# One edge stream of split f32r rows, two dense groups, sums in parts between gate blocks

**Trace summary.** One profiled execution on the slowest core, in us unless ns is written; L12 is line 12 of the kernel. 1 busy time (PEld: TensorE's weight loads), 2 busy tenths in 40 slices (PEclk: granted clock), 3 DMA queues, 4 the chain that ended last, 5 costly groups with the idle time before them and its releaser, 6 DMA issues.

```text
span 2818.8 us, 31563 instructions
## 1 busy us (share of the span) xinstructions
PE 1874.5 (66%) x7122; PEld 1404.0 (50%) x7123; DVE 627.4 (22%) x1236; ACT 333.4 (12%) x650; POOL 1505.5 (53%) x1774
## 2 busy tenths in 40 slices
PE   3736684857576757568568668568655765675678
PEld 0324262534445646457457457346534654554457
DVE  7411422323231211112012112112111211121112
ACT  0000020101010101001001112001101110111013
POOL 5776447364545474555654544654565547446640
PEclk9767696778778877789679789679778877887789
DMA  4333113121212232232222222322232223222220
GB/s 155 89 95 92 57 57 89 45 85 52 76 54 87 73 103 75 76 87 86 83 85 84 72 71 67 90 74 70 75 89 74 74 60 97 67 70 83 86 67 15
DMA packets 103600, 217.34 MB, mean 77 GB/s; under 512 B 37253, under 2 KB 56760, under 8 KB 103480
## 3 DMA queue, kind: packets, MB, share of 16 engines
q0 software_dynamic: 67392, 184.11, 22.4%
q10 hardware_dynamic: 32984, 25.63, 3.1%
q1 hardware_dynamic: 3202, 7.33, 0.7%
HBM read 210.58 MB, written 6.40 MB: 77 GB/s over the span
## 4 chain that ended last, share of the span: by engine, by line
PE 47%; another core or an unknown queue 26%; issue 17%; DVEq 4%; DVE 4%; ACT 1%; ACTq 0%; DMA 0%; SPq 0%
PE ps_blk L396 18%; PE ps_agg L339 16%; PE ps_y L405 3%; PE ps_blk L381 3%; PE ps_blk L383 3%; PE ps_win L320 2%; DVEq L694 1%; DVE hot_key L682 1%; DVEq L678 1%; DVE onehot L694 1%; PE ps_win L329 1%; PE ps_tr L320 1%; DVEq L690 0%; PE ps_tr L369 0%
## 5 line engine op out<-in xcount | busy, mean ns | idle before, releaser
L285 POOL DMA_INDIRECT rows<-in_x,idx x1404 | 1417.2, 1009 | 1171.6 <-issue 1098.1
L339 PE MATMUL ps_agg<-rows,onehot 128*125 x2760 | 784.4, 443 | 605.5 <-DVE onehot L694 419.3
L339 PEld LDWEIGHTS ps_agg<-rows,onehot 128*125 128x125 f32 x2760 | 580.0, 218 | 805.9 <-issue 704.6
L396 PE MATMUL ps_blk<-h_t,wih_sb 128*128 128x250 f32 x2400 | 581.1, 403 | 194.1 <-issue 115.4
L396 PEld LDWEIGHTS ps_blk<-h_t,wih_sb 128*128 128x128 f32 x2400 | 491.1, 206 | 283.7 <-issue 128.4
L694 DVE SCALAR_TENSOR_TENSOR onehot<-iota_f,tile_first,dst_f 128x500 f32 x345 | 255.4, 740 | 1276.3 <-remote 727.0
L702 DVE TENSOR_TENSOR tanh_g<-sig_i,tanh_g 128x250 f32<-128x250 f32 x100 | 42.0, 420 | 651.6 <-ACT tanh_g L507 516.2
L486 ACT ACTIVATE agg_n<-ps_agg 125x512 f32<-125x512 f32 x24 | 14.3, 597 | 1200.1 <-PE ps_agg L361 516.5
L320 PE MATMUL ps_win<-hot_key,hot_lo 128*128 x248 | 113.6, 610 | 38.5 <-DVE hot_key L682 29.2
L271 POOL COPY idx<-src_sb 128x4 int32 x352 | 81.9, 233 | 65.0 <-issue 62.8
L682 DVE TENSOR_TENSOR hot_key<-iota_h,rel 128x1960 f16 x92 | 107.8, 1171 | 0.8 <-issue 0.8
(11 more groups left out here) (106 smaller groups left out, 645.4 us busy)
## 6 DMA issues: line engine op xcount, KB each, us to landing
rows<-in_x,idx POOLq DMA_INDIRECT x1404
hot_key<-in_xb ACTq DMA_DIRECT2D x7, 896.0 KB
x_t<-in_xT ACTq DMA_DIRECT2D x50, 125.0 KB
x_n<-in_x ACTq DMA_DIRECT2D x50, 125.0 KB
out<-y ACTq DMA_DIRECT2D x50, 125.0 KB
wih_sb<-in_w_ihT SPq DMA_DIRECT2D x1, 2048.0 KB
wih_sb<-in_w_ihT SPq DMA_DIRECT2D x1, 1024.0 KB
src_sb<-in_srcT SPq DMA_DIRECT2D x1, 786.0 KB, 6.7
```

Source lines behind the costliest of these rows:

```text
L285: g.indirect_dma_start(rows[:, k * QC + j, :], None, x, bass.IndirectOffsetOnAxis(ap=idx[:, k, j:j + 1], axis=0)).then_inc(landed[k][j // ...
L339: last = mm(o, onehot[:, half * QC + j, :], rows[:, ds(slot + j, 1), :], start=False, stop=False)
L396: last = mm(o, wih_sb[:, k, col:col + P], h_t[:, k, :], start=(k == 0), stop=(k == KH - 1))
```

**Timings so far.**

| what | us |
|---|---|
| median of three runs (lowest, highest) | 2883.59 (2879.49, 2890.08) |
| profiled execution, its span | 2818.8 |
| TensorE busy in it | 1874.5 (66%) |
| GpSimd busy in it | 1505.5 (53%) |
| VectorE busy in it | 627.4 (22%) |
| ScalarE busy in it | 333.4 (12%) |
| hidden layer's products, L381 and L383, busy | 100.8 and 100.7 |
| last layer's products, L405, busy | 90.5 |
| adjacency times x, L329, busy | 53.4 |

**Task.**

```python
agg = jax.ops.segment_sum(x[src], dst, num_segments=6250)
h = relu(agg @ W_rel + b_rel + x @ W_root)            # 256 -> 512
gates = h @ W_ih.T + b_ih + b_hh                      # 512 -> 4 x 512
i, f, g, o = split(gates, 4)                          # f is not used
c = sigmoid(i) * tanh(g)
y = (sigmoid(o) * tanh(c)) @ W_fc + b_fc              # 512 -> 256
out = layernorm(x + y)
# dst = floor(6250 * u ** 2), u uniform; src uniform; dst sorted
```

**Patch.** Each f32 value of x is split on the chip into its upper bits and the rest, and both are written as a row of 2 KB to a DRAM tensor `x_parts`, in ten pieces; loads go over ScalarE's queue and stores over two queues. Gathers fetch these rows, and the sum is a product in f32r with 512 columns, whose two halves are added afterwards. The gathers form one stream of steps over all tiles; a step that straddles two tiles is used by both. Two groups (500 nodes) are dense, with 50 windows, five of them ahead of the first turn. Each tile's sum is in two parts, and the four parts of a group stand between the four gate blocks. The ring has 7 steps, the one-hot matrices have four buffers. Tiles run in order, without the pairing of front and back. The diff is cut.

```diff
-HEAD_TILES = GN // TN
-TAIL_TILES = TILES - HEAD_TILES
-SPAN = 5
+DENSE = 2
+FIRST_TILE = 2 * DENSE
+TILES = 2 * (GROUPS - DENSE)
 WN = 10
-WINDOWS = GN // WN
-TURN_WINDOWS = WINDOWS // SPAN
+GROUP_WINDOWS = GN // WN
+WINDOWS = DENSE * GROUP_WINDOWS
+EARLY_WINDOWS = 5
+SLOTS = (2, 1, 1, 1)
...
-RING = 13
+RING = 7
+HOTS = 4
+D_ROW = 2 * D_IN
+HIGH_BITS = -4096
...
+    x_parts = nc.dram_tensor("x_parts", (N_NODES, D_ROW), f32, kind="Internal").ap()
...
-        rows = sb("rows", [P, RING * QC, D_IN])
-        onehot = sb("onehot", [P, 2 * QC, TN])
+        rows = sb("rows", [P, RING * QC, D_ROW], f32r)
+        onehot = sb("onehot", [P, HOTS * QC, TN + 1], f32r)
...
+            for i in SP_PIECES:
+                sp.wait_ge(piece_split, i + 1)
+                sp.dma_start(x_parts_pieces[:, i * XR:(i + 1) * XR, :, :], parts[i % PARTS]).then_inc(piece_out[i % PARTS], 16)
+            for i in range(PARTS):
+                sp.wait_ge(piece_out[i], 16 * len(range(i, X_PIECES, PARTS)))
+            sp.dma_start(wroot_sb[:, :, :], w_root.rearrange("(k p) n -> p k n", p=P)).then_inc(weights_in, 16)
...
+            for i in range(X_PIECES):
+                low = parts[i % PARTS][:, :, 1, :]
+                pool.wait_ge(piece_high, i + 1)
+                g.tensor_tensor(low, low, parts[i % PARTS][:, :, 0, :], ALU.subtract).then_inc(piece_split, 1)
...
-                with pool.If(s == pool.snap(first_of_next, min_val=1, max_val=BIG)):
-                    pool.reg_add(tile, tile, 1)
-                    t = pool.snap(tile, min_val=1, max_val=TAIL_TILES)
-                    pool.reg_load(chunk_0, table[0:1, ds(t + T_CHUNK, 1)])
-                    pool.reg_load(first_of_next, table[0:1, ds(t + T_NEXT, 1)])
-                chunk = pool.snap(s * QC + pool.snap(chunk_0), min_val=0, max_val=CHUNKS - 1 + QC)
+                chunk = pool.snap(((s + group0) % STEPS) * QC, min_val=0, max_val=(STEPS - 1) * QC)
...
-                            rows[:, k * QC + j, :], None, x,
-                            bass.IndirectOffsetOnAxis(ap=idx[:, k, j:j + 1], axis=0)).then_inc(landed[k][j // (QC // 2)], 16)
-
+                            rows_f[:, k * QC + j, :], None, x_parts,
+                            bass.IndirectOffsetOnAxis(ap=idx[:, k, j:j + 1], axis=0)).then_inc(landed[k][j], 16)
...
+            def visit(o, s, u, hot, first=False):
                 slot = pe.snap((s % RING) * QC, min_val=0, max_val=(RING - 1) * QC)
                 pe.wait_ge(gathered, s + (RING + 1))
-                pe.wait_ge(onehot_ready, s + 1)
+                pe.wait_ge(hot_ready, u + 1)
                 for j in range(QC):
-                    last = mm(o, onehot[:, half * QC + j, :], rows[:, ds(slot + j, 1), :], start=False, stop=False)
-                last.then_inc(steps_summed, 1)
-
-            def tile_sum(t, a):
-
-                n = pe.value_load(table[0:1, ds(t * 2 + (T_N + a), 1)], min_val=2, max_val=MAX_STEPS)
-                base = pe.value_load(table[0:1, ds(t * 2 + (T_BASE + a), 1)])
-                o = ps_agg[0:TN, a * D_IN:(a + 1) * D_IN]
-                if a == 0:
-                    pe.wait_ge(agg_evac, t + 1)
-
-                    mm(ps_agg[0:TN, :], zero_bf[:, 0:TN], zero_bf[:, :], start=True, stop=False)
-
-                odd = pe.snap(base % 2, min_val=0, max_val=1)
-                end = pe.snap(base + n, min_val=2, max_val=TAIL_TILES * MAX_STEPS)
-                with pe.If(odd == 1):
-                    step_sum(o, base, 1)
-                with pe.Fori(base + odd, end, 2) as s:
-                    step_sum(o, s, 0)
-                    with pe.If(s + 1 < end):
-                        step_sum(o, s + 1, 1)
-                if a == 1:
-                    mm(ps_agg[0:TN, :], zero_bf[:, 0:TN], zero_bf[:, :], start=False, stop=True).then_inc(agg_done, 1)
+                    ins = mm(o, onehot[:, hot * QC + j, 0:TN], rows[:, ds(slot + j, 1), :].squeeze(1), start=(first and j == 0), stop=False)
+                    if j == 0 and not first:
+                        ins.then_inc(steps_summed, 1)
+                ins.then_inc(hot_used, 1)
+
+            def part_sum(t, a, part):
+                o = ps_agg[a][0:TN, :]
+                col = (T_MORE_A, T_MORE_B)[part] + a
+                more = pe.value_load(table[0:1, t + col:t + col + 1] if isinstance(t, int) else table[0:1, ds(t + col, 1)], min_val=1, max_val=STEPS - 1)
+                s0 = pe.snap(step_0, min_val=0, max_val=MAX_STEPS)
+                u0 = pe.snap(visit_0, min_val=0, max_val=MAX_VISITS)
+                if part == 0:
+                    pe.wait_ge(agg_evac, t + (a + 1))
+                    visit(o, s0, u0, 0, first=True)
+                with pe.Fori(0, more, HOTS) as i:
+                    for p in range(HOTS):
+                        with pe.If(i + p < more) if p > 0 else nullcontext():
+                            visit(o, pe.snap(s0 + i + (p + 1), min_val=1, max_val=MAX_STEPS), pe.snap(u0 + i + (p + 1 - part), min_val=0, max_val=MAX_VISITS),
+                                  (p + 1 - part) % HOTS)
+                pe.reg_add(step_0, step_0, more)
+                pe.reg_add(visit_0, visit_0, more)
+                if part == 0:
+                    pe.reg_add(visit_0, visit_0, 1)
+                else:
+                    mm(o, zero_bf[:, 0:TN], zero_bf[:, :], start=False, stop=True).then_inc(agg_done, 1)
...
-            def turn(n, first=False, t=None, begun=False, w=None, b=None, begin=None):
-
-
-
-                if begin is not None:
-                    tile_sum(begin, 0)
-                if t is not None:
-                    if first:
-                        windows(w)
-                    if not begun:
-                        tile_sum(t, 0)
-                    if w is not None and not first:
-                        windows(w)
-                    if b is not None:
-                        product_batch(b)
-                    tile_sum(t, 1)
-                if not first:
-                    gates(n - 1)
+            def turn(n, t=None, first=False, w=None, wins=(0, 0, 0, 0), k=None, batches=()):
+                for j in range(KH):
+                    if t is not None:
+                        part_sum(t, j // 2, j % 2)
+                    if not first:
+                        gates(n - 1, j)
+                    if wins[j] > 0:
+                        windows(w, wins[j])
+                        w = w + wins[j]
+                    if j < len(batches):
+                        product_batch(k, batches[j])
+                if w is not None:
+                    pe.wait_ge(win_evac, w + 2)
                 if t is not None:
                     transposes(t)
                 if not first:
                     last_layer(n - 1)
                 hidden(n)
 
-            turn(0, first=True, t=0, w=0)
-            with pe.Fori(1, SPAN) as n:
-                turn(n, t=n, w=n)
-            product = ps_win[:, 0:KI * GN]
-            pe.wait_ge(win_evac, WINDOWS + 2)
-            mm(product, zero_bf[:, 0:P], zero_bf[:, 0:KI * GN], start=True, stop=False)
-            with pe.Fori(0, X_BATCHES) as b:
-                turn(b + SPAN, t=b + SPAN, b=b)
-            mm(product, zero_bf[:, 0:P], zero_bf[:, 0:KI * GN], start=False, stop=True).then_inc(tr_done, 1)
-            turn(HEAD_TURN, begin=HEAD_TURN)
-            turn(HEAD_TURN + 1, t=HEAD_TURN, begun=True)
-            with pe.Fori(HEAD_TURN + 2, GROUPS) as n:
-                turn(n, t=n - 1)
-            gates(GROUPS - 1)
+            windows(0, EARLY_WINDOWS)
+            w = EARLY_WINDOWS
+            for n in range(4):
+                wins = SLOTS
+                turn(n, t=2 * n, first=(n == 0), w=w, wins=wins)
+                w += sum(wins)
+            product_begin(0)
+            turn(4, t=8, k=0, batches=(0, 1, 2, 3))
+            turn(5, t=10, k=0, batches=(4, 5, 6))
+            product_end()
+            turn(6)
+            with pe.Fori(0, 5) as r:
+                turn(r + 7, t=r * 2 + 12, w=r * 5 + GROUP_WINDOWS, wins=SLOTS)
+            product_begin(1)
+            turn(12, t=22, k=1, batches=(0, 1, 2, 3))
+            turn(13, t=24, k=1, batches=(4, 5, 6))
+            product_end()
+            turn(14)
+            with pe.Fori(15, GROUPS) as n:
+                turn(n, t=n * 2 - 2 * DENSE)
+            for j in range(KH):
...
+            def copy_low(t, a):
+                act.wait_ge(agg_done, t + (a + 1))
+                nc.scalar.activation(agg_n[:, a, :], ps_agg[a][0:TN, D_IN:D_ROW], ACT.Copy).then_inc(low_copied, 1)
...
+            for i in range(PARTS, X_PIECES):
+                act.wait_ge(piece_out[i - PARTS], 16)
+                act.dma_start(parts[i - PARTS][:, :, 1, :], x_pieces[:, i * XR:(i + 1) * XR, :]).then_inc(piece_in[i], 16)
+            for i in ACT_PIECES:
+                act.wait_ge(piece_split, i + 1)
+                act.dma_start(x_parts_pieces[:, i * XR:(i + 1) * XR, :, :], parts[i % PARTS]).then_inc(piece_out[i % PARTS], 16)
```

(174 more changed lines are left out.)

468 lines of the change are left out of this document (249 added, 219 removed).

**Effect.** The edit saved 19.8% of the run time.

The changed kernel takes 2341.77 us, median of six (2298.42 to 2361.92), against 2881.54 for the kernel before (2872.44 to 2890.08): ratio 0.8018, 95% interval 0.7956 to 0.8080. This ratio rests on the two fastest of the six executions (2298.42 and 2322.04 us), because the other four lie over 1.5% above the fastest; the medians alone give 0.8127. The profiled execution is the fastest and spans 2296.6 us.

What follows compares the result with a forecast made beforehand. Before, TensorE's stream set the end, with holes, and neither TensorE nor GpSimd alone was full; after, gathers were no longer the bound if they flow. Stage times made 2,095 us, plus 35 for waits: 2,130 us, range 1,980 to 2,350.

Steps and rivals of the forecast that it cites:

- the side: Whole kernel: faster than before by over 0.5%, chance 0.95; within 0.5% 0.01, slower 0.04.
- the overlap: Sums between gate blocks let the gather and TensorE streams run together; 24.54 us full-ring stand and 13.05 us gather wait cited.
- The shorter product: Sums on TensorE: one-pass f32r products of 512 columns make some 1,300 visits cost about 350 us against 784.4.
- The slow side that was named: Sums: f32r takes f32's passes, adding 700 us in place of saving 430, ending near 2,950 us; slower 0.04.
- The bytes: Gathers: bytes per gather double, to some 200 GB/s while GpSimd issues; expected to pass.
- The second dense group: With one unrounded stream, leaves about 1,125 of 1,404 gathers, 1,460 us, no longer the bound if it flows.
- The sum by turns: Whole kernel: stage times added to 2,095 us, plus 35 for waits at part boundaries, giving 2,130 us.
- until the first gathered product: Start and early windows: 155 us, with splitting and writing x hidden in part behind five early windows.
- first turn: First turn after the start: bound by gathers of 99 blocks, 100 us.
- next three, with windows: Three turns with windows after the first turn: 305 us.
- ten late turns: Ten late turns: 540 us, at 54 us each.
- ordinary waits: Gates, hidden and last layer: 36 us a turn, 43 with waits.

**Why the prediction was right on the side, the range and the overlap, and wrong in other terms of its sum.**

Forecast were 2,130 us with a range of 1,980 to 2,350; measured were 2341.77 us, eight microseconds inside the range's upper end. The gain was forecast at 26% and is 18.7% by the medians, 19.8% by the fastest executions. Terms booked too high and terms left out partly cancelled, so that the time fell inside the range is in part luck.

**The main cause is the place of the sums.** The forecast held that a group's sum, taken in parts between the gate blocks, lets gathers and TensorE run together. That was right, and more hangs on it than one of four terms: with the four parts put together again ahead of the gates and all else kept, the kernel took 2889.27 us (ratio to before 1.0014), so 547 us are lost with the order. With a ring of 14 steps, rows of 1 KB and f32 products, parts together took 2931.07 us and parts between the gates, there with a ring of seven, 2345.02: 586 us from the order. Everything else in the change gives nothing without it. Whether the order alone, put into the kernel before, would bring the whole gain, no run shows; nor is it tested what the lost pairing of front and back tiles costs when the parts stand together.

**Why order is worth so much.** A gather needs about 1.3 us of GpSimd, so the stream lasts 1,500 us even if nothing stops it, and it only runs while ring steps come free. Between the first and last gather (a pause is any time over 2 us from the end of one gather to the start of the next):

| kernel | gathers | first to last, us | pauses, us | the rest, us |
|---|---|---|---|---|
| before | 1404 | 2714 | 852 | 1862 |
| changed | 1148 | 2085 | 555 | 1530 |
| one dense group | 1260 | 2202 | 557 | 1645 |
| parts together | 1148 | 2640 | 1133 | 1507 |
| parts together, deep ring | 1176 | 2710 | 1180 | 1530 |

The last gather came at 2742 us before and at 2251 after: 332 us less of issuing and 297 less of pauses, less a first gather that comes 138 us later (28 and 166 us). With the parts together the saved issuing all turned into pauses. Between the gates, steps come free four times a turn, and the rows of the next part come in while TensorE works a gate block. With a ring of 14 steps the pauses stayed (1180 us), and one more wait showed: over the 92 starts of a part VectorE learnt more than 2 us late, 27 times and by 354.6 us in all, that TensorE was done with the part before (13 times and 71.2 us with the parts between the gates).

**The shorter product was mis-judged.** The forecast booked 430 us less of TensorE time as gain. The records are shorter (393.7 us busy against 784.4), but with f32 products of 256 columns back, the kernel took 2345.02 us (ratio to before 0.8134, against 0.8018 for the changed kernel, with intervals that overlap). TensorE had 663 us idle, and 240 us of longer products fell into it. The slow side that was named, f32r taking the passes of f32, did not come about: a product of 512 columns took 0.26 us. Its price was loose as well: 700 us more in place of 430 saved is 1,130 us on top of 2,130, or 3,260, and not the 2,950 given. How much of 700 us more the idle time would have taken in, no run shows; 240 is what was tested.

**The bytes were judged rightly.** Rows of 2 KB in place of 1 KB were expected to pass. With 1 KB rows and the same products the kernel took 2334.26 us, against 2341.77.

**The second dense group was right in its direction, but not in the reason.** The forecast counted fewer gathers and then declared GpSimd no longer the bound. With one dense group the kernel took 2427.45 us, although TensorE has less work there (1588.1 us busy against 1634.1): pauses stay (557 us and 555), and the 112 gathers saved are about 115 us of issuing, of which some 90 us show in the time.

**The sum by turns missed in more than one place.** By the ends of the hidden layers in the trace of the changed kernel:

| stage | forecast, us | trace, us |
|---|---|---|
| until the first gathered product | 155 | 218 |
| first turn | 100 | 160 |
| next three, with windows | 305 | 391 |
| turns 4 to 6 | 265 | 234 |
| turns 7 to 11 | 415 | 457 |
| turns 12 to 14 | 255 | 175 |
| ten late turns | 540 | 627 |
| tail, and the allowance of 35 | 95 | 35 |

The start was mis-sized by 63 us: the early windows were to hide the split of x, but VectorE takes the upper bits of the pieces first and the first window's product came at 131.7 us. The turns with product batches and the dense turns came cheaper than forecast, by 111 us together. The largest miss, 275 us over the first turn, the turns with windows and the ten late ones, goes with a term that the sum did not have at all: **the gathers cost more than GpSimd's time, for while they run TensorE's signals arrive late.** Without any gather, and with all instructions of TensorE, VectorE and ScalarE kept, the kernel took 1727.0 us, 615 less, with TensorE 87% busy and the granted clock at 0.954 in place of 0.848. The ten late turns, forecast at 540 us and measured at 627, took 445 there. The 615 us are the whole price of the gathers, waits for their rows included; how much of it is the late signals, the runs do not separate.

The forecast read the 194.1 us of idle time before the gates as seven or eight microseconds a turn of ordinary waits. At least in part they were signals that arrive late while gathers are under way: ScalarE read 48 of 400 blocks more than 2 us late before (307 us in all), 77 after (543 us), and none without gathers. The signals that VectorE and ScalarE give each other were not late once in 200. The trace of the kernel before showed it, in a gap of 17.46 us between gate blocks, in which ScalarE read a block 28.0 us after the end of its products.

The Trainium skill's page "Perfetto Trace Analysis", in "Per-instruction lifecycle: what the profiler-reported window actually captures", says that waiting for a semaphore and the time an update takes to reach the other engines lie outside the profiled window. The traces here agree: with the parts together and a ring of 14 steps, a signal that is late by 13.4 us is in no record's duration, only between the end of TensorE's record (2208.1 us) and the next one on VectorE (2221.5 us).

What stays open is how gathers hold the signals back. As the end of a product is modelled in the profile, it is open too whether a late signal was sent late or its product ended late. No run separates the issuing on GpSimd from the transfers and their semaphore updates, and as span and granted clock were recorded in every execution, none shows whether the recording has a part in it. It is not the bytes (2334.26 us with half of them, and 75 late blocks). It is not the loading of code either: the changed kernel and the one without gathers show the same instruction queues, 32 and 19 packets, and the second has no slow instruction. The Trainium skill's page "Runtime: NRT & Kernel Launch", in "Instruction fetch mechanics", names a branch out of the loaded code as such a stall; by that rule the kernel without gathers, which has the same code of TensorE and the same branches, should stall as well, and it has not one late hand-over in 400.

**What to carry to other kernels.**

Before a shorter operation is booked as gain, ask whether its engine has room: here 240 us of TensorE work could be put back for nothing, while moving the same work among the gate blocks was worth 547 us. Where one engine feeds another through a ring, consume in small parts spread over the consumer's other work; a deeper ring did not replace that. And where an engine waits long on another that had finished long before, look at what a third one is doing at that time, and run once without it: that one run gave the whole price of the gathers, 615 us.

**What the runs showed of the hardware that was not expected.**

- While GpSimd issues gathers, single signals from TensorE to ScalarE or VectorE came 2 to 30 us after the end of the product's record in place of 0.04 us; of 200 signals between VectorE and ScalarE none was over 2 us late in either trace. In the stretch looked at in the changed kernel TensorE's updates came in their order and one by one, with the delay growing from 2.9 to 18.2 us within 5 us of work.
- In the changed kernel short instructions of TensorE's and VectorE's sequencers took 700 or 1400 ns at times in place of 35 to 75. TensorE has 244 of over 600 ns, in the kernel without gathers none.
- How many are slow varies with no clear rule: 96 with f32 products, 281 with half-size rows, 617 with the parts together, none on TensorE in the kernel before, which still has 48 late hand-overs.
- The granted clock of TensorE was mostly the higher the less it stood idle, also where it had more to do: 0.765 with the parts together (1,121 us idle), 0.848 in the changed kernel (663), 0.897 with the longer f32 products in it (495), and 0.954 without gathers (229). It is no rule for every kernel: with the parts together and the f32 products it was 0.826 with 1,034 us idle, and in the kernel before 0.800 with 944.
